# Graph layers and graph attention: VectorE's order at the start of a layer

## What was changed

In `vector_layers`, for layers 1 and 2. Before, VectorE's order was: epilogue 0, a_lo of unit 0, xs_lo of the first four tiles (three of them, as tile 2 is native), a_lo of unit 1, epilogue 1. After, it is: epilogue 0, the xs_lo of the first four tiles, epilogue 1, a_lo of unit 0, a_lo of unit 1. The other engines' programs stay as they are.

```diff
@@ -736,11 +736,8 @@
                 else:
                     if since == 0:
                         epilogue(dve, b, layer - 1, 0)
-                        make_lo(dve, b, u)
                         for t in range(TG):
                             split_x_lo(dve, b, layer, t)
-                    if since == 1:
-                        make_lo(dve, b, u)
                         epilogue(dve, b, layer - 1, 1)
                     if since in EPILOGUE_AT:
                         epilogue(dve, b, layer - 1, 2 + EPILOGUE_AT.index(since))
@@ -748,7 +745,7 @@
                         split_x_lo(dve, b, layer, since - SPLIT_AT + TG)
                 if u + 1 < NU and HI_ON_DVE[u + 1]:
                     make_hi_dve(dve, b, end, u + 1)
-                if SPLIT_UNIT[u] and (layer == 0 or since >= 2):
+                if SPLIT_UNIT[u]:
                     make_lo(dve, b, u)
```

## The computation

```python
deg = sum(adj, axis=-1)
dinv = (deg + 1e-6) ** -0.5
adj_norm = dinv[:, :, None] * adj * dinv[:, None, :]
h = relu(adj_norm @ x @ W1 + b1) + x
h = relu(adj_norm @ h @ W2 + b2) + h
x = (adj_norm @ h @ W3 + b3) + h
# attention layer
h = x @ W_w.T + W_b
e = (h @ A) @ h.T
e = e + e.T
att = softmax(where(adj > 0, e, -9e15), axis=1) * adj
h2 = relu(att @ h)
coeff = concat([x, h2], -1) @ gate_w + gate_b
out = coeff * x + (1 - coeff) * h2
```

## Baseline

| what | value |
|---|---|
| time, median of 3 runs | 2361.36 us (2359.61 to 2363.53) |
| time of the profiled execution | 2359.61 us |
| its span | 2357.8 us |
| PE (TensorE) busy | 2219.2 us, 94% |
| DVE (VectorE) busy | 1834.4 us, 78% |
| ACT (ScalarE) busy | 1591.5 us, 67% |
| POOL (GpSimd) busy | 602.4 us, 26% |
| DVE L661, a_lo, 576 times | 697.6 us, 1231 ns each |
| chain that ended last | PE 60%, DVE 16%, DMA 8%, ACT 7% |

### Profiler output for the unedited kernel

One profiled execution on the slowest core, in us unless ns is written; L12 is line 12 of the kernel. 1 busy time (PEld: TensorE's weight loads), 2 busy tenths in 40 slices (PEclk: granted clock), 3 DMA queues, 4 the chain that ended last, 5 costly groups with the idle time before them and its releaser, 6 DMA issues.

```text
span 2357.8 us, 26276 instructions
## 1 busy us (share of the span) xinstructions
PE 2219.2 (94%) x8422; PEld 1472.4 (62%) x8422; DVE 1834.4 (78%) x2755; ACT 1591.5 (67%) x2414; POOL 602.4 (26%) x231
## 2 busy tenths in 40 slices
PE   5699999999999999999999999999999999999997
PEld 2376665766666665766557666576665666567754
DVE  3577788877797788976889777887789778798754
ACT  0277776777758686687776877677775777755474
POOL 2101271013700155001630016201270014600164
PEclk8899999999999999999999999999999999999999
DMA  9624375443854348443673436644284534740001
GB/s 198 133 70 159 106 173 130 155 153 92 175 130 165 126 126 174 116 163 111 160 166 118 159 120 155 145 139 160 81 193 118 165 134 117 170 106 1 25 23 42
DMA packets 382297, 303.84 MB, mean 129 GB/s; under 512 B 25680, under 2 KB 349392, under 8 KB 382160
## 3 DMA queue, kind: packets, MB, share of 16 engines
q1 hardware_dynamic: 364880, 294.29, 47.4%
q10 hardware_dynamic: 17280, 7.87, 1.5%
HBM read 276.89 MB, written 25.17 MB: 128 GB/s over the span
## 4 chain that ended last, share of the span: by engine, by line
PE 60%; DVE 16%; DMA 8%; ACT 7%; issue 4%; SPq 3%; POOL 1%; DVEq 0%; POOLq 0%; ACTq 0%
PE ps_z L970 16%; PE ps_z L858 9%; DMA deg_rows<-in_adj_dram 8%; PE ps_z L865 6%; DVE a_lo L661 6%; PE ps_z L867 5%; PE ps_z L869 5%; PE ps_e L954 4%; PE ps_e L956 4%; PE ps_e L958 4%; ACT deg_rows L423 3%; SPq L364 3%; ACT a_hi L467 2%; DVE ps_e L681 2%; PE ps_e L880 2%
## 5 line engine op out<-in xcount | busy, mean ns | idle before, releaser
L661 DVE TENSOR_TENSOR a_lo<-adj_t,a_hi 128x1024 fp32r<-128x1024 f32 x576 | 697.6, 1231 | 168.0 <-ACT a_hi L467 166.9
L467 ACT ACTIVATE a_hi<-adj_t 128x1024 fp32r<-128x1024 f32 x512 | 532.4, 1051 | 227.3 <-PE ps_z L869 217.1
L1004 POOL TENSOR_TENSOR prob<-prob,adj_t 128x2048 f32<-128x2048 f32 (+1 forms) x128 | 479.1, 3743 | 259.4 <-ACT prob L577 259.4
L865 PE MATMUL ps_z<-a_hi,xs_lo 128*128 128x512 f32 x1152 | 425.5, 450 | 58.8 <-DVE a_lo L661 48.7
L970 PE MATMUL ps_z<-prob,h_norm 128*128 128x512 f32 x1024 | 459.7, 593 | 11.9 <-issue 10.7
L867 PE MATMUL ps_z<-a_hi,xs_hi 128*128 128x512 f32 x1152 | 359.6, 393 | 0.0
L869 PE MATMUL ps_z<-a_lo,xs_hi 128*128 128x512 f32 x1152 | 356.3, 390 | 0.0
L858 PE MATMUL ps_z<-adj_t,xs_full 128*128 128x512 f32 x768 | 354.0, 592 | 0.0
L993 POOL TENSOR_TENSOR feat<-feat,bias 128x512 f32<-128x512 f32 x32 | 58.3, 1821 | 1076.9 <-DVE xs_lo L646 1076.9
L970 PEld LDWEIGHTS ps_z<-prob,h_norm 128*128 128x128 f32 x1024 | 193.0, 189 | 215.8 <-issue 206.7
L865 PEld LDWEIGHTS ps_z<-a_hi,xs_lo 128*128 128x128 f32 x1152 | 203.8, 189 | 182.9 <-issue 105.8
(11 more groups left out here) (85 smaller groups left out, 2184.2 us busy)
## 6 DMA issues: line engine op xcount, KB each, us to landing
deg_rows<-in_adj_dram SPq DMA_DIRECT2D x224, 512.0 KB, 4.3
stage<-in_adj_dram SPq DMA_DIRECT2D x896, 128.0 KB, 3.2
first<-in_adj_dram SPq DMA_DIRECT2D x64, 256.0 KB, 7.5
feat<-in_x_dram SPq DMA_DIRECT2D x64, 128.0 KB, 3.5
x_dram<-feat SPq DMA_DIRECT2D x32, 256.0 KB, 2.3
h_dram<-h_rows SPq DMA_DIRECT2D x40, 192.0 KB, 2.1
h_in<-h_dram ACTq DMA_DIRECT2D x120, 64.0 KB, 3.1
x_back<-x_dram SPq DMA_DIRECT2D x40, 192.0 KB, 2.8
```

Source lines behind the costliest of these rows:

```text
L467: nc.scalar.activation(a_hi[BUFFER[u]][:], half_columns(t, h), ACT.Copy).then_inc(s_hi_act, 1)
L661: nc.vector.tensor_tensor(a_lo[BUFFER[u]][:], half_columns(t, h), a_hi[BUFFER[u]][:].bitcast(F32), ALU.subtract).then_inc(s_lo, 1)
L865: nc.tensor.matmul(ps_z[g], xs_lo[:, t], chunk_of_unit(hi, g), start=t == 0, stop=False)
L1004: nc.gpsimd.tensor_tensor(r, r, adj_t[:, t, cols], ALU.mult).then_inc(s_prob, 1)
```

## Forecast, written ahead of the run

TensorE was taken as nearly full at the 16 layer starts, with VectorE feeding it and setting the pace at unit 3. 16 x 0.85 = 13.6 us, less 2.5, gave 2361.4 + 11 = 2372.5 us, range 2364 to 2384.

## Measured

The kernel now needs 0.99% more time.

| kernel | median us | range | runs |
|---|---|---|---|
| before | 2360.49 | 2356.74 to 2364.23 | 6 |
| after | 2384.18 | 2378.77 to 2389.16 | 6 |

The change made the kernel slower: the ratio after to before is 1.0099, 95% interval 1.0080 to 1.0118, some 23.7 us. The profiled execution of after took 2380.55 us, its span is 2378.8 us, 21.0 us over that of before.

A forecast was written before the change was run, and what follows sets the result against it.

The forecast's parts named there:

- a late first unit: At the 16 layer starts, TensorE starts unit 0 some 1.2 us late, its a_lo ready at 996.7 against 995.39 us.
- how much of it stays: At unit 3, VectorE sets the pace in both orders, so about 0.85 us of the 1.2 stays per place, 13.6 us in all.
- what later waits swallow: Later in the layers and behind ScalarE, part of TensorE's 48.7 us of waits absorbs delay: 2.5 us taken off.
- The way to the other side: Later waits swallow all the delay, earlier xs_lo and feat save a ScalarE wait: 2359 us; chance of within 0.2%: 0.13.

## Looking back

### Why the direction was right and the size half of what was measured

**Why the kernel got slower.** At the start of layers 1 and 2 of each graph, 16 places in all, VectorE now makes the first a_lo (that of unit 0), which TensorE needs to begin the layer, behind three xs_lo, for which it waits on ScalarE, and behind epilogue 1. TensorE's first matmul of layer 1 comes 5.44 us instead of 4.00 us behind epilogue 0 (graph 3), and after what TensorE waited for later in the old order is taken off, 1.22 us are lost at each of the 16 places: 19.5 us. With a_lo of unit 0 left in its old place and epilogue 1 alone moved, the time was that of before (ratio 0.9999, 0.9990 to 1.0008). So the place of that one a_lo is the cause. Behind the xs_lo alone it cost some 0.9 us a place, and behind epilogue 1 as well 1.22.

**Right: a late first unit, and in most of its size.** The prediction put TensorE's delay at unit 0 at 1.2 us; the trace has 1.44 at the starts of layer 1. The a_lo was ready when the prediction's rows said, 5.3 us behind the start of epilogue 0's last instruction. But 5.3 less the 4.0 at which TensorE wanted it is 1.3 and not 1.2, and TensorE's first matmul comes 0.14 us behind it.

**Wrong: how much of it stays.** The prediction said that VectorE sets the pace at unit 3 in both orders, and that 0.85 us of the delay therefore stays. In the trace after, a_lo of unit 3 is ready 0.36 us before TensorE gets to it. From unit 0 on TensorE runs through its own 6.0 us of work, so its delay at unit 0 counts, less the 0.22 us that it had lost between units 0 and 3 before, waiting for the a_lo of unit 3: 1.44 - 0.22 = 1.22. The term should have been the larger of two delays at unit 3, TensorE's and VectorE's. VectorE's, which the prediction took, had nearly the right size, 0.91 us in the trace after. An experiment agrees: with only a_lo of unit 0 behind the xs_lo, and GpSimd out of the way, each place cost 0.85 to 1.04 us and the kernel 2374.65 us.

In seven of the eight graphs layer 2 begins otherwise than the place from which the prediction read its rows. TensorE wanted unit 0 there 2.79 us behind epilogue 0 and not 4.00 (graph 3), and it waited over 1 us longer ahead of unit 3. Both differences cancel in what stays, 1.21 to 1.25 us where the clock held, but not in the idle time.

**Missing: the clock.** The prediction had no term for it. At the start of layer 2 in seven graphs TensorE now idles 2.43 us. In the two profiles of the kernel after, the granted clock fell to half for 3.4 us at three and at five of these seven places, each then costing 1.3 to 1.7 us more. With 1.28 us of that idle time filled by matmuls that do nothing else, the clock stayed full and the kernel took 2378.4 us instead of 2386.1 us on the same chip. That such falls also make the kernel after scatter more (2378.8 to 2389.2 us) than the one before (2356.7 to 2364.2) is likely but not shown. Half and full are the two levels that the Trainium skill, "TensorE: Matmul & The Clock Gate", Part 1, gives as 1.2 and 2.4 GHz; the pair of matmuls that took 0.63 us at the full clock and 1.05 us behind the fall agrees with the direction.

**Not shown: what later waits swallow.** The prediction took 2.5 us off for it. In the first profile after, the stretches outside the 16 places were 3.3 us shorter than in before. But with epilogue 1 alone moved, where the time stayed that of before, the same stretches were 3.2 us longer, and with TensorE's idle time filled they were 2.6 us longer. One profile differs from another there by as much as the term. A part of the 3.3 is that the clock fell twice in the attention layers of before and once in those of after.

**The sum.** For the two profiled executions it is 2359.61 + 19.5 for the places, + 4.8 for three falls of the clock, - 3.3 elsewhere = 2380.6; the one of after took 2380.55 us. The forecast was 2372.5 us with an upper end of 2384; the median of 2384.18 us lies a hair above that end. The loss of 23.7 us was twice the 11 us forecast: some 6 us of what was missing are the 1.22 in place of 0.85 at 16 places, and about 5 to 8 us are the falls of the clock.

**The way to the other side** (the later waits, set by ScalarE and the row loads, swallow all of it) did not come about: the kernel is slower by nearly all that the 16 places lost.

### What to carry to other kernels

Before moving a producer's operation back in its queue, follow both engines to the point where they meet again, and take the larger delay, not that of the engine that seems to set the pace. An operation that fills the time in which another engine makes the next input can be free; here a_lo of unit 0, 1.22 us long, was, and behind that input it delayed VectorE by 0.9 us. If a wait of TensorE grows to some two microseconds, look at the granted clock behind it, in more than one execution, since the fall does not come every time.

### What the runs showed of the hardware

- TensorE's granted clock fell to half for 3.4 us behind idle times of 2.43 us, in 3 of 7 and 5 of 7 such places in two profiles of the same kernel, and did not behind those of 1.27 us (9 places in each) or of 1.31 to 1.48 us (7 places, with TensorE's idle time partly filled). In the attention layers it fell behind some idle times of 1.8 us, twice in the profile of before and once in the first of after, and in the kernel with epilogue 1 alone moved it fell once behind 1.96 us in a layer. Each fall at the start of a layer cost 1.3 to 1.7 us.
- One GpSimd addition of 128x512 and VectorE's a_lo (two inputs in SBUF, 128x1024) hold each other up: with the addition released during the first of two a_lo, the addition took 2.16 us instead of 1.28 and the second a_lo 2.33 us instead of 1.22, in all eight graphs. Released during an a_lo with an epilogue behind it, as in before, the addition took 2.15 us and VectorE lost nothing. Wholly beside an epilogue, each of whose instructions reads one input from PSUM, both ran at their usual length. Held back until the second a_lo was done, the addition took 1.28 us and the kernel was 10 us faster (2384.8 to 2374.65, on two chips on which before took 2361.76 and 2361.74). The Trainium skill, "GPSIMD Engine Reference", Specifications, says that GpSimd's interfaces to SBUF are shared with VectorE, with contention for VectorE's instructions that have two SBUF inputs; these numbers agree.
